# A Mamba cross-attention and expert block: expert bias carried by row 0 of the weights, softplus of two batch elements in PSUM, retuned task positions

## The chip, the cores and the metric

One NeuronCore of a Trainium2 chip runs the whole program. The metric is the device time of one execution in microseconds (us), the median of several runs. The profiled execution is one of them, with its own time.

## The reference, cut to what matters

Four batch elements of 256 tokens. A Mamba (selective scan) block reads the context, is gated by the normalized x and added to x. Then each token is normalized again and passed through its two best of eight experts.

```python
def ssm(hidden_states, z, ...):
    u = silu(causal_conv4(in_proj_w @ hidden) + conv_b)          # 256 channels
    dt_lo, Bm, Cm = split(x_proj_w @ u)                          # 8, 16, 16 rows
    delta = softplus(dt_proj_w @ dt_lo + dt_proj_b)
    for t in tokens:                                             # the scan
        state = state * exp(delta[t] * A) + (delta[t]*u[t]) * B[t]
        y[t] = state @ C[t]
    return (y + D * u) * silu(z)

def ffn(x, gate_w, gate_b, expert_w, expert_b):
    top = top_k(x @ gate_w + gate_b, 2)
    all_out = relu(x @ expert_w[e] + expert_b[e])  for e in 0..7
    return mean of the two chosen

x = x + tanh(g0) * ssm(ctx, layernorm(x))
x = x + tanh(g1) * ffn(layernorm(x))
```

## The kernel before

The scan is cut into 32 steps, eight for each batch element (`b` 0 to 3), and each step into two banks of 512 columns, so 64 banks `m` in all. For each bank TensorE spreads `delta` and `delta*u` over 128 partitions (`spread_unit`, tiles `delta_ps` and `du_ps`, L1067, or L1070 for the first four banks, which read `vals` directly instead of the DMA-shuffled `stack`), ScalarE takes the exponential (`exp_delta`, tile `da`, L632), VectorE multiplies by B (`make_dbu`, L843) and scans (`scan`, L852). For each step GpSimd multiplies the states by C (`scale_states`, L581) and TensorE sums them into `y_ps` (`sum_states`, L1111).

Everything else is a task with a bank at which each engine does its part, in order, after that bank's own work. Three tables set the banks. `PREPARE` (negative numbers, counted back from the element's first bank) holds the preparation of elements 1 to 3: projections into the two slots of PSUM called `work` (`dt_lo`, `b_rep`, `c_rep`, `dt0`, `dt1`), the softplus on ScalarE (`soft`) and VectorE (`delta`, lines L820 to L834), and the split of the result into three bf16 parts (`high` and `mid` on ScalarE, `rest` L499 and `low` L509 on GpSimd), each of which SyncE sends through DRAM into `stack` (`turn_parts`). `FINISH` holds what follows an element's scan (`gate`, `yt`, `residual`, `normalize`, `xt`, `logits`, `choose`), and `UNITS_FROM`, `UNITS_IN` place its 16 expert units, each one token tile times one expert. Elements 0 and 1 finish inside the loop, eight units of element 2 and all of element 3 in the tail behind the scan.

An expert unit is three matmuls into a `work` slot: the bias, as `ones` times three bf16 rows (L1152), and two halves of the weights (L1154). ScalarE then does relu times mask (L736). The bias rows are made on GpSimd at the start (L477 to L486) and moved by DMA. For units 1 to 14 of element 3 VectorE adds the bias instead (`add_bias`, L921, from rows that SyncE repeats over the partitions), which also frees the slot, and ScalarE does relu in SBUF (L732). VectorE adds the result onto x1 (`onto`, L969).

The scan restarts at each strip because column 0 of `delta` is set to 1e30 (L834), whose exponential is 0.

Of the kernel before, what the change touches and what calls it, by code (L numbers as in the profile page):

```python
# [25 lines left out]
P = 128  # L26
NB = 4
# [21 lines left out]
RESET = 1.0e30  # L49
A_LEAST = 1e-27  # L50
# [15 lines left out]
for _name, _n in (("conv_w", H * DC), ("conv_b", H), ("dt_b", H), ("a_log", H * NK * NJ), ("d", H), ("g", 2),  # L66
                  ("gate_b", NE), ("gate_w", 2 * NE), ("iota", NE), ("power", NB * H)):
    COLS[_name] = slice(_at, _at + _n)
    _at += _n
# [8 lines left out]
    (("dt_lo", -16), ("b_rep", -16), ("c_rep", -15), ("dt0", -14), ("dt1", -15), ("soft", -14), ("delta", -12), ("high", -11), ("rest", -11), ("mid", -9), ("low", -8)),  # L78
    (("dt_lo", -27), ("b_rep", -25), ("c_rep", -23), ("dt0", -22), ("dt1", -22), ("soft", -21), ("delta", -18), ("high", -17), ("rest", -17), ("mid", -12), ("low", -8)),
    (("dt_lo", -26), ("b_rep", -25), ("c_rep", -24), ("dt0", -23), ("dt1", -22), ("soft", -20), ("delta", -18), ("high", -17), ("rest", -17), ("mid", -12), ("low", -10)),  # L80
# [8 lines left out]
FINISH = ((("gate", 4), ("yt", 4), ("residual", 6), ("normalize", 8), ("xt", 9), ("logits", 10), ("choose", 13)),  # L89
          (("gate", 4), ("yt", 5), ("residual", 6), ("normalize", 7), ("xt", 8), ("logits", 9), ("choose", 10)),  # L90
          (("gate", 2), ("yt", 4), ("residual", 5), ("normalize", 7), ("xt", 8), ("logits", 9), ("choose", 10)))
UNITS_FROM = (14, 14, 10, 14)
# [4 lines left out]
FINISH_BEHIND = (1, 2, 10, 11)  # L97
AHEAD_OF_C = ('low',)
# [95 lines left out]
SCHEDULE = schedule()  # L194


def flamingo_block(nc, ctxt, inpt, xpt, dtwt, vecs, ident_in, pick_in, gather_in, direct_in, x_in, ew_in, eb_in, out):
    es = ExitStack()
    with es:
# [24 lines left out]
        eb = sb("eb", [P, NE * DI // P])  # L224
# [70 lines left out]
        ones_made, eb_split, eb_cleared = sem("ones_made"), sem("eb_split"), sem("eb_cleared")  # L295
# [18 lines left out]
        dve_step, skip_made = sem("dve_step"), sem("skip_made")  # L314
# [83 lines left out]

        block = es.enter_context(nc.Block())

        @block.sync
        def _(sp):
# [9 lines left out]
            sp.dma_start(ident[:], ident_in).then_inc(ld_sel, 16)  # L412

# [828 lines left out]
```

## Time and profile before

| | |
|---|---|
| median of three runs | 202.4 us (202.22 to 204.39) |
| profiled execution | 201.7 us, span 199.9 us |
| busy | PE 175.3, VectorE 174.8, ScalarE 127.2, GpSimd 122.4 us |
| mean granted TensorE clock | 0.878 |

The span is the profiled part of the execution, and 1.8 us of the time lie around it. No engine is busy all the time, so a share of the span says little; each stretch has to be looked at alone: the start (to 30 us), element 0 and 1 (to 92 us), element 2 and 3 (to 167 us) and the tail.

### The profile page before, as it was taken

Reading aid. Unit: us, or ns where it says so; the run is one execution under the profiler, and the core shown is the slowest. Engines: PE = TensorE matmul, PEld = TensorE weight load, DVE = VectorE, ACT = ScalarE, POOL = GpSimd, SP = SyncE. Lnnn points to the kernel's source line nnn. Section 1 sums busy time; section 2 is a strip of 40 time slices with the busy share of each in tenths; the row PEclk is TensorE's granted clock in tenths of the full one; section 3 lists DMA queues with packets and bytes.
Section 4 is the critical chain, followed back from the end, with each engine's and each line's share of the span. In section 5 each row is a group of like instructions: output and inputs, shape, how many; then the busy total and the mean of one; then the engine's idle time right before and its main releaser. Section 6 shows DMA issues by size and latency. Waiting matters only on the chain.

```text
span 199.9 us, 3015 instructions
## 1 busy us (share of the span) xinstructions
PE 175.3 (88%) x984; PEld 100.6 (50%) x984; DVE 174.8 (87%) x300; ACT 127.2 (64%) x282; POOL 122.4 (61%) x95
## 2 busy tenths in 40 slices
PE   8699996469865889899898999999999999899993
PEld 7269761024220134433465556566565666677761
DVE  0795999999999999969999979988898796699994
ACT  2487669998945445866578486567578473334552
POOL 0051339559964957976799999999999591200000
PEclk9999996559755558965899999999999999999999
DMA  5900334923511021050010417400000000001020
GB/s 190 352 17 3 92 92 134 358 68 105 160 50 52 0 71 37 1 156 0 3 56 0 107 43 183 144 0 0 0 3 2 0 0 5 0 26 50 28 84 26
DMA packets 18368, 13.49 MB, mean 67 GB/s; under 512 B 1864, under 2 KB 17712, under 8 KB 18224
## 3 DMA queue, kind: packets, MB, share of 16 engines
q1 hardware_dynamic: 17024, 12.19, 20.3%
q10 hardware_dynamic: 1328, 1.10, 1.8%
q8 instruction: 8, 0.13, 0.3%
q14 instruction: 8, 0.07, 0.1%
HBM read 9.08 MB, written 4.19 MB: 66 GB/s over the span
## 4 chain that ended last, share of the span: by engine, by line
PE 30%; POOL 20%; DVE 19%; issue 15%; ACT 8%; DMA 6%; POOLq 1%; SPq 1%; DVEq 0%; ACTq 0%
PE work L1154 10%; POOL state L581 9%; DVE state L852 7%; DVE du_ps L843 4%; DMA ctx<-ctxt 3%; PE du_ps L1067 3%; PE y_ps L1111 3%; PE du_ps L1035 3%; ACT da L632 2%; PE delta_ps L1067 2%; PE work L1051 2%; POOL vals_rest L499 2%; ACT gate_z L647 2%; DVE x L969 2%; DVE relus L921 2%
## 5 line engine op out<-in xcount | busy, mean ns | idle before, releaser
L581 POOL TENSOR_TENSOR state<-state,c_rep 128x1024 f32<-128x1024 f32 x31 | 73.3, 2373 | 17.8 <-DVE state L852 17.6
L852 DVE TENSOR_TENSOR_SCAN state<-da,du_ps 128x512 f32<-128x512 f32 x64 | 77.3, 1210 | 0.1
L632 ACT ACTIVATE da<-delta_ps,a_neg 128x256 f32<-128x256 f32 x128 | 53.2, 472 | 18.9 <-PE delta_ps L1067 14.8
L1154 PE MATMUL work<-ew,xnt 128*128 128x256 f32 x256 | 64.8, 385 | 0.4
L843 DVE TENSOR_TENSOR du_ps<-du_ps,b_rep 128x512 f32<-128x512 f32 x64 | 43.6, 682 | 7.2 <-PE du_ps L1067 5.7
L1154 PEld LDWEIGHTS work<-ew,xnt 128*128 128x128 f32 x256 | 44.6, 193 | 9.8 <-DVE relus L921 2.0
L736 ACT ACTIVATE relus<-work,mask 128x256 f32<-128x256 f32 x50 | 23.8, 475 | 31.2 <-PE work L1154 25.4
L1067 PE MATMUL du_ps<-stack,spread 96*128 96x512 bf16 x60 | 27.4, 457 | 11.4 <-DVE state L852 9.5
L1067 PE MATMUL delta_ps<-stack,spread 96*128 96x512 bf16 x60 | 27.5, 459 | 0.0
L1111 PE MATMUL y_ps<-state,gather 128*32 128x256 f32 x256 | 23.6, 451 | 0.0
L1067 PEld LDWEIGHTS du_ps<-stack,spread 96*128 96x128 bf16 x60 | 6.3, 104 | 29.9 <-DVE state L852 17.0
L1051 PE MATMUL work<-u,w_xp 128*128 128x256 f32 (+1 forms) x48 | 13.5, 409 | 1.9 <-ACT u L638 1.9
L499 POOL TENSOR_TENSOR vals_rest<-vals,parts 128x1024 f32<-128x1024 f32 (+1 forms) x5 | 8.7, 1740 | 9.6 <-ACT parts L692 9.6
L1152 PE MATMUL work<-eb_rows,ones 128*128 128x256 bf16 x50 | 13.9, 279 | 0.2 <-ACT xnt L716 0.2
L1111 PEld LDWEIGHTS y_ps<-state,gather 128*32 128x32 f32 x256 | 5.6, 116 | 15.2 <-issue 13.4
L732 ACT ACTIVATE relus<-relus,mask 128x256 f32<-128x256 f32 x14 | 7.1, 508 | 7.0 <-DVE relus L921 7.0
L509 POOL TENSOR_TENSOR parts<-vals_rest,parts 128x1024 bf16<-128x1024 f32 (+1 forms) x5 | 8.7, 1745 | 4.2 <-ACT parts L699 4.2
L1051 PEld LDWEIGHTS work<-u,w_xp 128*128 128x128 f32 (+1 forms) x48 | 7.2, 162 | 7.0 <-issue 2.6
L1152 PEld LDWEIGHTS work<-eb_rows,ones 128*128 128x128 bf16 x50 | 4.9, 97 | 10.8 <-issue 8.1
L1035 PE MATMUL du_ps<-ones 128*128 128x128 bf16 x118 | 8.8, 242 | 1.0 <-POOL ones L474 1.0
L806 DVE SCALAR_TENSOR_TENSOR conv<-delta_ps,vec,conv 128x510 f32<-128x510 f32 (+2 forms) x6 | 4.1, 742 | 6.3 <-ACT conv L621 6.2
L1035 PEld LDWEIGHTS du_ps<-ones 128*128 128x128 bf16 x118 | 8.2, 110 | 2.0 <-POOL ones L474 1.0
(104 smaller groups left out, 211.2 us busy)
## 6 DMA issues: line engine op xcount, KB each, us to landing
turn<-parts SPq DMA_DIRECT2D x9, 256.0 KB, 2.6
stack<-turn SPq DMA_DIRECT2D x18, 128.0 KB, 2.9
ew<-ew_in SPq DMA_DIRECT2D x1, 2048.0 KB, 8.0
xs<-x_in ACTq DMA_DIRECT2D x1, 1024.0 KB, 8.4
out<-x SPq DMA_DIRECT2D x8, 128.0 KB, 1.7
turn<-parts SPq DMA_DIRECT2D x6, 128.0 KB, 1.9
stack<-turn SPq DMA_DIRECT2D x12, 64.0 KB, 2.2
ctx<-ctxt SPq DMA_DIRECT2D x2, 256.0 KB, 4.5
```

What stands on the lines that cost most here:

```text
L499: nc.gpsimd.tensor_tensor(vals_rest[:, :, hs], vals[:, :, hs], parts[:, b % 2, 0, :, hs], ALU.subtract).then_inc(rest_done, 1)
L581: nc.gpsimd.tensor_tensor(strips, strips, c_wide, ALU.mult).then_inc(scaled, 1)
L632: ins = nc.scalar.activation(da[:, m % DA_RING, cols], delta_ps[:, m % 2, cols], ACT.Exp, scale=a_neg[:, at:at + 1])
L736: nc.scalar.activation(relus[:, tile % 2, e * DI:(e + 1) * DI], ps, ACT.Relu, scale=mask[:, b, unit // NE, e:e + 1]).then_inc(free_of("exp ...
L843: nc.vector.tensor_tensor(bank, bank, b_wide, ALU.mult).then_inc(dbu_done, 1)
L852: nc.vector.tensor_tensor_scan(state[:, m // NU % RING, cols], da[:, m % DA_RING, :], du_ps[:, m % DU_RING, :], 0.0, ALU.mult, ALU.add).th ...
L1035: nc.tensor.matmul(du_ps[:, DU_RING - 1, 0:P], ones[:], ones[:], start=True, stop=True)
L1051: ins = nc.tensor.matmul(ps[0:cols.stop - cols.start, :], w_xp[:, h, cols], u[:, b, h, :], start=(h == 0), stop=(h == H - 1))
L1067: return nc.tensor.matmul(bank, spread[:, k, :], stack[:, b % 2, which, strips, :], start=True, stop=True)
L1111: ins = nc.tensor.matmul(y_ps[j * STRIP:(j + 1) * STRIP, h, :], gather[:, k, :], state[:, i % RING, j * L:(j + 1) * L], start=False, stop= ...
L1152: nc.tensor.matmul(ps, ones[:], eb_rows[:, cols], start=True, stop=False)
L1154: ins = nc.tensor.matmul(ps, xnt[:, b, t, k, :], ew[:, k, cols], start=(k == 0 and rows), stop=(k == 1))
```

## The change

Each row of a normalized x sums to zero, so feature 0 is minus the sum of the others. The weights' row 0 is subtracted from all rows of `ew` and of the gate's weights, feature 0 of `xn` becomes the constant 1, and row 0 of `ew` then holds the expert bias, loaded by one DMA. The bias matmuls, `add_bias` and the repeated rows go. In their place SyncE loads row 0 repeated over the partitions (into `relus`, still unused then) and the weights in four parts, right behind its first loads, and GpSimd subtracts in four pieces of 128x1024: three ahead of `rest` of element 0's first half, one between it and its `low`.

Column 0 of `da` is set to zero once, `exp_delta` writes columns 1 to 255 of each strip, and the memsets of `vals` go. For elements 2 and 3 the result of the softplus' exponential, and what VectorE makes of it, stay in the two `work` slots, until ScalarE copies it to `vals` in `high`; `dt0` is put in slot 0. The tables of positions change.

```diff
 PREPARE = (
-    (("dt_lo", -16), ..., ("dt0", -14), ("dt1", -15), ("soft", -14), ("delta", -12), ("high", -11), ("rest", -11), ("mid", -9), ("low", -8)),
+    (("dt_lo", -16), ..., ("dt0", -15), ("dt1", -15), ("soft", -15), ("delta", -12), ("high", -10), ("rest", -12), ("mid", -8), ("low", -8)),
...
-UNITS_FROM = (14, 14, 10, 14)
+UNITS_FROM = (15, 14, 9, 14)
+SHIFT_PIECES = 4
+SHIFT_FIRST = (3, 1, 0, 0, 0)
...
+            sp.dma_start(first_rows, ew_in[0:1, 0, :].broadcast_to([P, NE * DI])).then_inc(ld_first, 16)
+            for n in range(2 * EW_PARTS):
+                k, cols = weights_part(n)
+                sp.dma_start(ew[:, k, cols], ew_in[:, k, cols]).then_inc(ld_ew[n], 16)
             turn_parts(0)
-            sp.dma_start(ew[:], ew_in).then_inc(ld_ew, 16)
+            sp.wait_ge(ew_shifted, SHIFT_PIECES)
+            sp.dma_start(ew[0:1, 0, :], eb_in).then_inc(ld_bias, 16)
...
+            def shift_weights(n):
+                if n == 0:
+                    pool.wait_ge(ld_first, 16)
...
+                pool.wait_ge(ld_ew[n * 2 * EW_PARTS // SHIFT_PIECES], 16)
+                nc.gpsimd.tensor_tensor(ew[:, k, cols], ew[:, k, cols], first_rows[:, cols],
+                                        ALU.subtract).then_inc(ew_shifted, 1)
...
-                    cols = slice(j * L, (j + 1) * L)
+                    cols = slice(j * L + 1, (j + 1) * L)
...
+                if in_psum(b):
+                    for h in range(H):
+                        nc.scalar.activation(vals[:, 0, h, :], exp_of(b)[:, h, :], ACT.Copy).then_inc(
+                            free_of(f"dt{h}", b), 1)
...
+                e = exp_of(b)[:, hs]
+                rest = e if in_psum(b) else sp_rest[:, hs]
+                link(nc.vector.scalar_tensor_tensor(out=rest, in0=sp_one[:, hs], scalar=-1.0, in1=e, op0=ALU.add,
+                                                    op1=ALU.subtract))
...
-                nc.vector.memset(vals[:, 0, hs, 0:1], RESET).then_inc(vals_done, 1)
...
-                rows = biased_by_vector(b, unit)
-                if not rows:
-                    nc.tensor.matmul(ps, ones[:], eb_rows[:, cols], start=True, stop=False)
                 for k in range(2):
-                    ins = nc.tensor.matmul(ps, xnt[:, b, t, k, :], ew[:, k, cols], start=(k == 0 and rows),
-                                           stop=(k == 1))
+                    ins = nc.tensor.matmul(ps, xnt[:, b, t, k, :], ew[:, k, cols], start=(k == 0), stop=(k == 1))
```

First place: GpSimd at the start, before, from its first own memset to the end of element 0's split (`vals_rest` is written by `rest`, `parts` by `low`).

```order
L474 MEMSET ones 128x128
L477 CAST ebp<-eb 128x16
L479 ISA
L479 TENSOR_TENSOR eb_rest<-eb,ebp 128x16
L481 CAST ebp<-eb_rest 128x16
L483 TENSOR_TENSOR eb<-eb_rest,ebp 128x16
L485 CAST ebp<-eb 128x16
L486 MEMSET eb_rows 128x2048
L499 TENSOR_TENSOR vals_rest<-vals,parts 128x2x256
L509 TENSOR_TENSOR parts<-vals_rest,parts 128x2x256
```

The same place after (`ew<-ew,relus` is a piece of the subtraction).

```order
L482 MEMSET ones 128x128
L483 MEMSET da 128x8
L485 MEMSET xn 128x2
L487 ISA
L487 TENSOR_TENSOR gate_w<-vec 128x16
L498 TENSOR_TENSOR ew<-ew,relus 128x1024 x3
L510 TENSOR_TENSOR vals_rest<-vals,parts 128x2x256
L498 TENSOR_TENSOR ew<-ew,relus 128x1024
L520 TENSOR_TENSOR parts<-vals_rest,parts 128x2x256
```

Three pieces now stand ahead of the first `rest` and one ahead of the first `low`.

Second place: TensorE from the transposes of element 3's `xn` (`xt`) to its end, before (`vec,xnt` is `logits`).

```order
L1128 MATMUL work<-ident,xn 128x128 x4
L1152 MATMUL work<-eb_rows,ones 128x256
L1154 MATMUL work<-ew,xnt 128x256 x2
L1138 MATMUL work<-vec,xnt 128x8 x4
L1152 MATMUL work<-eb_rows,ones 128x256
L1154 MATMUL work<-ew,xnt 128x256 x2
L1152 MATMUL work<-eb_rows,ones 128x256
L1154 MATMUL work<-ew,xnt 128x256 x2
L1152 MATMUL work<-eb_rows,ones 128x256
L1154 MATMUL work<-ew,xnt 128x256 x2
L1152 MATMUL work<-eb_rows,ones 128x256
L1154 MATMUL work<-ew,xnt 128x256 x30
```

The same place after, to its end.

```order
L1142 MATMUL work<-ident,xn 128x128 x4
L1165 MATMUL work<-ew,xnt 128x256 x2
L1153 MATMUL work<-gate_w,xnt 128x8 x4
L1165 MATMUL work<-ew,xnt 128x256 x34
UNCONDITIONAL_BRANCH
```

Behind `logits` stood three units of element 2 and 16 of element 3 (one more row with the last unit follows before); now 34 matmuls, 17 units, so one of element 2 is left. Two moved into the loop.

Third place: ScalarE around element 1's softplus and the gates of z (`gate_z`), before.

```order
L670 ACTIVATE sp_abs<-work,vec 128x256
L671 ACTIVATE sp_relu<-work,vec 128x256
L632 ACTIVATE da<-delta_ps,a_neg 128x256 x2
L670 ACTIVATE sp_abs<-work,vec 128x256
L671 ACTIVATE sp_relu<-work,vec 128x256
L680 ACTIVATE sp_exp<-sp_abs 128x512
L682 ACTIVATE sp_one<-sp_exp 128x512
L684 ACTIVATE sp_ln<-sp_one 128x512
L632 ACTIVATE da<-delta_ps,a_neg 128x256 x4
L642 ACT_TABLE_LOAD
```

The same place after.

```order
L694 ACTIVATE sp_abs<-work,vec 128x256
L696 ACTIVATE sp_relu<-work,vec 128x256
L694 ACTIVATE sp_abs<-work,vec 128x256
L696 ACTIVATE sp_relu<-work,vec 128x256
L706 ACTIVATE sp_exp<-sp_abs 128x512
L708 ACTIVATE sp_one<-sp_exp 128x512
L710 ACTIVATE sp_ln<-sp_one 128x512
L654 ACTIVATE da<-delta_ps,a_neg 128x255 x6
L664 ACT_TABLE_LOAD
```

The exponentials of bank 4 moved from between the two halves to behind the whole softplus.

## Rows read from the trace of the kernel before

**Rows 1.** The page: TensorE's granted clock in tenths, 40 slices of 5 us

```profile
PEclk9999996559755558965899999999999999999999
```

**Rows 2.** 130 to 150 us: busy us of PE, PEld, VectorE, ScalarE, GpSimd; clock

```profile
130.00:150.00 20.00, 19.57 (x124) 12.28 (x123) 17.80 (x26) 12.84 (x30) 18.93 (x16) 1.00 0.00 1
```

**Rows 3.** Groups of instructions: busy us, mean ns, idle before and its releaser

```profile
L1154 PE MATMUL work<-ew,xnt 128*128 128x256 f32 x256 | 64.8, 385 | 0.4
L843 DVE TENSOR_TENSOR du_ps<-du_ps,b_rep 128x512 f32<-128x512 f32 x64 | 43.6, 682 | 7.2 <-PE du_ps L1067 5.7 <-issue 1.0 <-PE du_ps L1070 0.3
L499 POOL TENSOR_TENSOR vals_rest<-vals,parts 128x1024 f32<-128x1024 f32 x3 | 6.4, 2129 | 0.9 <-ACT parts L692 0.9
```

**Rows 4.** The tail: start us, us, engine, line, tiles

```profile
176.99 0.95 PE L1138 MATMUL work<-vec,xnt 128*128 128x8 f32 x8
178.79 0.28 PE L1152 MATMUL work<-eb_rows,ones 128*128 128x256 bf16 x1
180.75 0.27 PE L1152 MATMUL work<-eb_rows,ones 128*128 128x256 bf16 x1
180.86 14.63 PE L1154 MATMUL work<-ew,xnt 128*128 128x256 f32 x60
195.43 1.03 PE L1154 MATMUL work<-ew,xnt 128*128 128x256 f32 x4
179.94 0.18 DVE L911 TENSOR_TENSOR mask<-mask 128x16 f32<-128x16 f32 x1
```

**Rows 5.** VectorE's softplus beside GpSimd, elements 1 and 2

```profile
32.48 5.11 POOL L581 TENSOR_TENSOR state<-state,c_rep 128x1024 f32<-128x1024 f32 x2
34.11 1.27 DVE L820 SCALAR_TENSOR_TENSOR sp_rest<-sp_one,sp_exp 128x512 f32<-128x512 f32 x1
35.41 2.72 DVE L823 TENSOR_TENSOR sp_rest<-sp_ln,sp_rest 128x512 f32<-128x512 f32 x1
57.10 1.65 DVE L820 SCALAR_TENSOR_TENSOR sp_rest<-sp_one,sp_exp 128x512 f32<-128x512 f32 x1
61.05 0.70 DVE L843 TENSOR_TENSOR du_ps<-du_ps,b_rep 128x512 f32<-128x512 f32 x1
```

**Rows 6.** The start, in order of time

```profile
15.94 0.43 DVE L820 SCALAR_TENSOR_TENSOR sp_rest<-sp_one,sp_exp 128x256 f32<-128x256 f32 x1 [1.25 <-ACT sp_one L682]
17.80 0.06 DVE L834 MEMSET vals<- 128x1 f32 x1
18.86 1.08 PE L1070 MATMUL du_ps<-vals,direct 128*128 128x256 f32 x4
22.34 1.16 POOL L509 TENSOR_TENSOR parts<-vals_rest,parts 128x512 bf16<-128x512 f32 x1 [1.93 <-ACT parts L699]
...
24.18 2.31 SPq L434 DMA_DIRECT2D stack<-turn  x4
...
29.42 0.39 PE L1067 MATMUL du_ps<-stack,spread 96*128 96x512 bf16 x1
30.69 0.67 DVE L843 TENSOR_TENSOR du_ps<-du_ps,b_rep 128x512 f32<-128x512 f32 x1
```

**Rows 7.** DMA: KB and us to landing; rate (last column) of loads and repeated rows

```profile
stack<-turn SPq DMA_DIRECT2D x12, 64.0 KB, 2.2
...
ew<-ew_in SPq DMA_DIRECT2D x1, 2048.0 KB, 8.0
...
9.00:10.00 1.00, 1.00 (x8) 0.43 (x7) 1.00 (x3) 0.91 (x2) 0.00 (x0) 1.00 0.94 342
10.00:11.00 1.00, 1.00 (x21) 1.00 (x19) 1.00 (x2) 1.00 (x2) 0.77 (x4) 1.00 0.23 79
122.00:123.00 1.00, 1.00 (x9) 0.80 (x6) 1.00 (x2) 0.41 (x2) 1.00 (x2) 1.00 0.85 242
```

**Rows 8.** A wait in element 1, and ScalarE's exponentials near the gates of z

```profile
87.80 0.70 DVE L843 TENSOR_TENSOR du_ps<-du_ps,b_rep 128x512 f32<-128x512 f32 x1 [1.51 <-PE du_ps L1067]
30.27 0.86 ACT L632 ACTIVATE da<-delta_ps,a_neg 128x256 f32<-128x256 f32 x2
```

More of the change, by code:

```diff
@@ L48 @@
 EPS = 1e-5
-RESET = 1.0e30
-A_LEAST = 1e-27
 PAIR = 2
@@ L191, in schedule, with in_psum, in_slots @@
     return at
-SCHEDULE = schedule()
+def in_psum(b):
+    return b >= 2
+def in_slots(at):
+    slots = {"yt": NT, "xt": NT, "dt_lo": 1, "b_rep": 1, "c_rep": 1, "dt0": 1, "dt1": 1, "logits": 1, "expert": 1}
+    used = len(FIRST)
+    for tasks in at:
+        for place in range(len(tasks)):
+            if tasks[place][0] == "dt0" and in_psum(tasks[place][1]) and used % WORK:
+                tasks[place:place + 2] = tasks[place + 1], tasks[place]
+            used += slots.get(tasks[place][0], 0)
+    return at
+SCHEDULE = in_slots(schedule())
 def flamingo_block(nc, ctxt, inpt, xpt, dtwt, vecs, ident_in, pick_in, gather_in, direct_in, x_in, ew_in, eb_in, out):
@@ L382, in await_read, with exp_of @@
             eng.wait_ge(work_free[k % WORK], k // WORK + 1)
+        def exp_of(b):
+            if not in_psum(b):
+                return sp_exp[:]
+            assert order["dt0", b] % WORK == 0 and abs(order["dt1", b] - order["dt0", b]) == 1
+            return work[:, :, 0:L]
         def free_of(*item):
@@ L460, in _ @@
                         turn_parts(task[1])
-                    if task[0] == "gate" and task[1] == NB - 2:
-                        repeat_bias()
                     if task[0] in ("combine", "finish"):
@@ L582, in scale_states @@
                                         ALU.mult).then_inc(scaled, 1)
+            shifts = [range(sum(SHIFT_FIRST[:n]), sum(SHIFT_FIRST[:n + 1])) for n in range(len(SHIFT_FIRST))]
             for n in range(len(halves_of(0))):
+                for piece in shifts[2 * n]:
+                    shift_weights(piece)
                 rest(0, n)
+                for piece in shifts[2 * n + 1]:
+                    shift_weights(piece)
                 low(0, n)
+            for piece in shifts[-1]:
+                shift_weights(piece)
             pool.wait_ge(z_vars, 1)
@@ L599, in _ @@
                     scale_states(i)
+                for n, step in enumerate(SHIFT_STEPS):
+                    if step == i:
+                        shift_weights(sum(SHIFT_FIRST) + n)
                 for task in SCHEDULE[NU * i] + SCHEDULE[NU * i + 1]:
```

159 lines of the change are left out of this document (66 added, 93 removed).

## The prediction

> **What bounds the kernel now.** I read the granted clock first, then the busy time by stretch, then the order of time in the places the edits touch. The clock [rows 1] is at its upper level of 2.4 GHz (9) up to 30 us, mostly at 1.2 GHz (5) from 35 to about 90 us, and full from 100 us to the end. In the first part TensorE waits for others, and a matmul saved there saves little. Later, from 130 to 150 us, the view by stretch [rows 2] shows TensorE busy 19.57 of 20.00 us, more than VectorE (17.80). VectorE's multiply by B is where the wait shows: 5.7 us of its idle time end with TensorE's `du_ps` [rows 3]. So elements 2 and 3 are bound by TensorE with VectorE close behind, the tail by TensorE behind the gate's `logits` matmul, and the part before 90 us by VectorE.
>
> **A unit's price.** The last unit's four weight instructions take 1.03 us from first start to last end [rows 4], of which the last one alone is 0.385 [rows 3], so they start 0.215 apart and a unit without a bias costs 0.87 us of TensorE. With it, two units take 180.75 - 178.79 = 1.96 [rows 4], 0.98 each. A bias matmul on the path is worth 0.11 us at full clock, not the 0.27 that its row shows.
>
> **The tail.** Before, `logits` starts at 176.99 and the last matmul ends at 195.43 + 1.03 = 196.46: 19.47 us for `logits`, three units of element 2 and sixteen of element 3. Fifteen of the latter start between 180.86 and 195.43 at 14.57 / 15 = 0.97 each, though they have no bias matmul: VectorE's bias add frees the slot there, and it has two operations for each unit. After, ScalarE's relu frees the slot, VectorE has one operation, and 0.87 holds. `logits` (0.81), one unit of element 2 and two of element 3 reach 180.4. The third needs the first one's slot, whose relu waits for the mask, ready at 179.94 + 0.18 = 180.12 [rows 4]; VectorE's order ahead of it is as long as before. With a relu of 0.5 and two hand-overs the third starts at 180.8, and 14 units end at 180.8 + 14 x 0.87 + 0.17 = 193.15. **Minus 3.3 us.** Four units stand between the last `spread` and element 3's `y_ps` sums in both versions, 4 x 0.11: **minus 0.4.**
>
> **Elements 2 and 3 in the loop.** From the first wait of VectorE there (119 us) to the last spread, TensorE runs 25 units before, and 27 after (element 0 starts a bank later, element 2 a bank earlier and denser). 25 x 0.98 - 27 x 0.87 = **minus 1.0.** It could not be more than VectorE's 5.7 us of waits, nor less than zero, as long as the sums of GpSimd keep up. Element 3's `c_rep` (0.9 us) comes into the loop ahead of this stretch, where VectorE has no wait; I count nothing for it, and 0.9 if that cover is gone.
>
> **Softplus in the slots.** For element 1, VectorE's L820 and L823 took 1.27 and 2.72 us while GpSimd ran two operations without a pause [rows 5]; for element 2, L820 took 1.65. Without such a neighbour one takes 0.69. Both read two operands from SBUF. The scan's multiply by B, with one operand in PSUM, takes 0.682 in the mean of 64 [rows 3], beside a GpSimd that is busy 18.93 of 20.00 us [rows 2]. So element 2's four operations, 57.10 to 61.05, become four of 0.7 and their gaps, 2.95: **minus 1.0.** Element 3 shows no such loss. The two copies that ScalarE adds are at most the 0.86 of two exponentials [rows 8], twice, and hide in ScalarE's idle time; if not, 0.9 each. Slots held from `dt0` to `high` could hold back units; none is placed there, `c_rep` having been moved behind. The memsets cost 0.06 each [rows 6]; three are on VectorE's path: **minus 0.2.** 255 columns for 256 in `da` change nothing that I can price: one of 128 operations takes between 0 and a few ns more or less.
>
> **Positions.** VectorE waits 1.51 us in the scan of element 1, at 87.80 [rows 8], behind `logits`, `dt1` and `c_rep` on a TensorE at half clock. After, `c_rep` has gone, but the second `dt` waits for the slot of `logits`, which VectorE frees at `choose`. Between 0 and 1.2 saved; **minus 0.5.** ScalarE now runs element 1's whole softplus before one more pair of exponentials (0.86, [rows 8]), which VectorE's scan needs, and the gates of z follow: between 0 and 0.9 lost, **plus 0.5.** SyncE's turn of the parts is not moved past anything but five DMA issues, which are done before its first wait ends. The bias DMA stands behind the first turn and waits for the pieces, but SyncE has nothing else to do until element 1.
>
> **The start.** This is the unknown. GpSimd's four pieces are each as large as the `rest` of a later element, 2.13 us [rows 3]. The first loads end at about 10.2 (342 GB/s, and 79 KB left in the next us, [rows 7]). Behind them 1 MB of repeated row needs 3.1 us at that rate, or 4.3 at the 242 of the repeated bias rows; the first part of `ew` 1.5 more. The 2 MB of `ew` took 8.0 to land, 6.1 of it transfer, so up to 1.9 must be added: the first piece starts between 14.8 and 17.9. VectorE's softplus of element 0 runs from 15.94 to 17.8 [rows 6], four operations with two SBUF operands each, and TensorE's first spread, at 18.86, waits for it with 1.0 us in hand.
>
> Early end: all four wait, and pieces and operations alternate as in [rows 5]: 15.8 + 3 x 2.13 + 4 x 0.43 = 23.9 instead of 17.8, less the 1.0 in hand, **5.1 us** late. Late end: they pass, but then `rest` and `low` of element 0, through at 23.5 [rows 6], must wait for 4 x 2.13 from about 17.5, and with about 1.16 for each of the two end at 17.5 + 8.5 + 2.3 = 28.4 at the latest, 4.9 us later. Of that some is in hand: SyncE's issues behind `low` end at 24.18 + 2.31 = 26.49 [rows 6], and with 2.2 to landing [rows 7] `stack` is there at 28.7, 0.7 before bank 4's spread at 29.42; that takes 0.39, and VectorE uses it only at 30.69 [rows 6], another 0.9. 4.9 - 1.6 = **3.3 us** late. I take **plus 3.4**, close to the late end, since a first piece after 16.4 lets VectorE's first operations pass, and more than half of the landing times lie there.
>
> The rows give 342 GB/s. The Trainium skill ("SBUF — State Buffer", The DMA setup-cost knee) fits a transfer as about 2 us and its bytes at 436 GB/s. By that the first piece starts some 1 us earlier, nearer to the full alternation, the start would cost 4.1 and the sum be 0.7 us higher; no row here shows that rate while several loads run.
>
> **Sum.** The profiled execution took 201.7 us (span 199.9 and 1.8 around it). 201.7 - 3.3 - 0.4 - 1.0 - 1.0 - 0.2 - 0.5 + 0.5 = 195.8; with the start, 199.2. The median of the runs is 0.7 above that execution, so the forecast on its scale is **199.9 us**, 1.2% below 202.4.
>
> **Rivals.** (a) The start is free: the pieces fall into GpSimd's idle time ahead of its first `rest` and hold up nobody. For it speaks that idle time; against it the 8.5 us of pieces and the landing. 195.8 + 0.4 + 0.7 = 196.9 us.
>
> (b) Slower: the alternation at the start in full, 5.1 us, TensorE idle from 18.9 to 24 and its clock at 1.2 GHz, as it went after 30 us when TensorE had gaps [rows 1]; the spreads of bank 0 then take twice their 1.08 less overlap, 1.7 more in all; and the second half's softplus, behind the first scan, meets the fourth piece, 2.1 more. 195.8 + 8.9 + 0.7 = 205.4 us. It decides if the first part of `ew` lands before 15.9 and the next two within 2.5 us each. The stretched rows [rows 5] speak for it, the slow rate of repeated rows [rows 7] against.
>
> The Trainium skill ("SBUF — State Buffer", Who interferes with whom) calls the pair of ports that VectorE and GpSimd share an exclusive lock, held for a whole instruction, so whoever starts first blocks the other. That is what would make (b) out of an early landing, and the stretched L820 and L823 [rows 5] agree.
>
> (c) The gains do not come: TensorE's time in the loop is eaten by the two denser units and `c_rep`, waits for the two slots stay, and 1.0, 0.5 and half of the softplus' 1.0 vanish. 199.9 + 2.0 = 201.9 us. For it speaks that TensorE's own waits in the loop are for slots; against it that the tail does not depend on that.
>
> **How the numbers follow.** Forecast 0.50 (its own range 198 to 201.5), (a) 0.22, (b) 0.13, (c) 0.15. A change under 1% (200.4 to 204.4) can hardly be told from none. Faster: 0.65 of the forecast's range and (a), 0.55. Slower: most of (b), 0.11. The rest, 0.34. The range 196.6 to 203.8 leaves out the lower part of (a) and most of (b).
>
> **What would show it.** In the changed profile: units 0.87 apart behind `logits`, 17 of them; no wait over 0.7 in the softplus of elements 2 and 3; L820 to L832 of element 0's first half long, or its `low` late; the first spread later than 18.86 and bank 4's later than 29.42. The prediction is wrong if the start shows no delay at all, if the clock falls before 30 us, or if units in the loop do not come closer together.

## The result and the profile after

The changed kernel took 206.4 us (median of six runs, 205.7 to 207.1), the kernel before 202.4: a ratio of 1.019, interval 1.014 to 1.024. It is slower, where faster was forecast. Medians are over all runs; ratios and intervals leave out the runs that the record marks as slow. The profiled execution has a span of 204.8 us against 199.9.

The start of each bank's scan (L852 before, L882 after) tells where the 4.9 us arise. The table gives the start before, and how much later it is in the changed kernel and in five of the experiments below; the last row is the end of the last matmul. Two neighbouring rows of a column differ by what the banks between them lost.

| bank | before, us | after | late | late_u2 | late_old | late_e3 | late_sbuf |
|---|---|---|---|---|---|---|---|
| 0 | 22.31 | +6.36 | +0.17 | +1.32 | +1.39 | +0.62 | +1.14 |
| 13 | 54.27 | +7.36 | +1.04 | +2.79 | +2.93 | +2.00 | +2.62 |
| 15 | 61.66 | +6.18 | -0.14 | +1.61 | +1.75 | +0.83 | +5.63 |
| 27 | 85.08 | +5.84 | -0.49 | +1.00 | +1.14 | +0.23 | +5.25 |
| 36 | 105.82 | +7.46 | +1.12 | +1.21 | +2.34 | -1.29 | +7.93 |
| 43 | 122.48 | +6.88 | +0.54 | +0.63 | +1.76 | +1.47 | +7.35 |
| 53 | 141.94 | +6.90 | +0.56 | +0.65 | +1.38 | +1.09 | +7.38 |
| 62 | 164.38 | +8.91 | +2.57 | +0.36 | +0.26 | +0.80 | +9.39 |
| end | 196.46 | +5.08 | -1.26 | -1.76 | -1.89 | -1.31 | +5.57 |

So the start lost 6.36, banks 27 to 36 lost 1.6, banks 53 to 62 lost 2.0, the tail gave back 3.8, and the stretches between gave back 1.1 together. Each column is one execution, and kernels with the same start (late to late_sbuf) differ by up to 1.2 us at bank 0, so the differences down a column say more than its level.

Three rows of the page of the changed kernel, 40 slices of 5.1 us: granted clock, busy share of the DMA engines, and their rate. The clock falls in the fifth and sixth slices, before 30 us, where [rows 1] has none; the loads run at 411 GB/s in the third, not at the 342 and 242 of [rows 7].

```profile
PEclk9999879755975569995569999999999999999999
DMA  6995022300172026100107200000000000000220
GB/s 179 361 411 212 26 74 80 106 27 0 54 199 57 0 89 179 43 0 0 53 0 202 61 0 0 0 3 0 0 0 0 5 0 0 5 0 26 77 77 26
```

The start of the changed kernel in order of time answers to [rows 6].

```profile
15.29 7.34 POOL L498 TENSOR_TENSOR ew<-ew,relus 128x1024 f32<-128x1024 f32 x3 [11.64 <-DMA ew<-ew_in]
16.65 1.28 DVE L849 SCALAR_TENSOR_TENSOR sp_rest<-sp_one,sp_exp 128x256 f32<-128x256 f32 x1 [1.25 <-ACT sp_one L708]
17.97 2.46 DVE L852 TENSOR_TENSOR sp_rest<-sp_ln,sp_rest 128x256 f32<-128x256 f32 x1
20.46 2.45 DVE L859 TENSOR_TENSOR vals<-sp_relu,sp_rest 128x256 f32<-128x256 f32 x1
22.94 0.43 DVE L864 TENSOR_TENSOR vals<-vals,u 128x256 f32<-128x256 f32 x1
23.51 1.12 PE L1082 MATMUL du_ps<-vals,direct 128*128 128x256 f32 x4 [3.91 <-DVE vals L864]
24.27 1.02 DVE L1013 TENSOR_SCALAR a_neg<-a_exp 128x32 f32<-128x32 f32 x1
24.45 1.89 PE L1082 MATMUL delta_ps<-vals,direct 128*128 128x256 f32 x4
25.22 2.35 POOL L498 TENSOR_TENSOR ew<-ew,relus 128x1024 f32<-128x1024 f32 x1
28.67 1.21 DVE L882 TENSOR_TENSOR_SCAN state<-da,du_ps 128x512 f32<-128x512 f32 x1
...
29.80 0.40 DVE L849 SCALAR_TENSOR_TENSOR sp_rest<-sp_one,sp_exp 128x256 f32<-128x256 f32 x1
```

GpSimd runs three pieces back to back from 15.29 on. VectorE's four operations, 0.42 or 0.43 each before, take 1.28, 2.46, 2.45 and 0.43 and end at 23.37 instead of 17.74. The first spread comes 4.65 late. TensorE, idle for 3.91 us, then runs the next four matmuls in 1.89 instead of 1.03, and the first scan is 6.36 late. The second half's L849 (29.80) is as short as ever: the fourth piece had ended.

The tail answers to [rows 4].

```profile
185.43 0.95 PE L1153 MATMUL work<-gate_w,xnt 128*128 128x8 f32 x8
186.24 15.30 PE L1165 MATMUL work<-ew,xnt 128*128 128x256 f32 x68
```

Behind `logits` stand 17 units in 15.30 us, 0.90 each in the mean. A pause for the mask is in that: from 190.30 to 201.58 ScalarE starts 14 relus, one for each unit, 0.87 apart. From the start of `logits` to the end of the last matmul it is 201.54 - 185.43 = 16.11 us, where it was 19.47.

The middle and the last banks of the scan hold rows that the forecast had not seen. First banks 31 to 34, then 58 to 62.

```profile
100.20 0.59 PE L1079 MATMUL du_ps<-stack,spread 96*128 96x512 bf16 x1 [2.85 <-DVE state L882]
...
103.84 1.91 PE L1165 MATMUL work<-ew,xnt 128*128 128x256 f32 x4
106.22 0.70 DVE L873 TENSOR_TENSOR du_ps<-du_ps,b_rep 128x512 f32<-128x512 f32 x1 [0.74 <-PE du_ps L1079]
107.06 1.13 PE L1165 MATMUL work<-ew,xnt 128*128 128x256 f32 x4
```

```profile
162.37 1.97 PE L1165 MATMUL work<-ew,xnt 128*128 128x256 f32 x8
163.42 1.26 POOL L570 TENSOR_TENSOR relus<-relus 128x512 f32<-128x512 f32 x1
163.44 1.27 DVE L935 CAST top_f<-top_at 128x4 f32<-128x4 uint32 x1
165.78 1.99 PE L1165 MATMUL work<-ew,xnt 128*128 128x256 f32 x8 [0.43 <-ACT relus L763]
168.03 0.70 DVE L873 TENSOR_TENSOR du_ps<-du_ps,b_rep 128x512 f32<-128x512 f32 x1 [1.08 <-PE du_ps L1079]
170.44 1.99 PE L1165 MATMUL work<-ew,xnt 128*128 128x256 f32 x8
172.69 0.70 DVE L873 TENSOR_TENSOR du_ps<-du_ps,b_rep 128x512 f32<-128x512 f32 x1 [1.13 <-PE du_ps L1079]
```

In the middle TensorE sat idle for 2.85 us while VectorE did element 3's softplus, and ran its first units afterwards at half clock (1.91 for the four matmul instructions of a unit, which take 1.03 at full clock), ahead of spreads for which VectorE then waited 0.74. In the last banks pairs of units (x8) stand ahead of a spread, and VectorE waits 1.08 and 1.13. All of VectorE's waits for `du_ps` were 5.7 us in [rows 3]; they are 8.2 now.

### The profile page after: what moved, and what is told of

It reads as the page before. It is cut to its first block, busy times and chain, and to the rows that moved or that the text cites. A ratio compares the mean times of both kernels' runs of the same rounds, so it can differ in the third digit from the quotient of the medians.

```text
span 204.8 us, 2888 instructions
## 1 busy us (share of the span) xinstructions
PE 171.1 (84%) x934; PEld 100.1 (49%) x934; DVE 175.0 (85%) x281; ACT 128.9 (63%) x286; POOL 127.3 (62%) x96
## 4 chain that ended last, share of the span: by engine, by line
PE 49%; DVE 27%; issue 11%; ACT 8%; DMA 2%; POOL 1%; POOLq 1%; SPq 0%; DVEq 0%; ACTq 0%
PE work L1165 21%; DVE state L882 11%; PE du_ps L1079 5%; PE y_ps L1123 5%; DVE du_ps L873 5%; ACT da L654 4%; PE delta_ps L1079 4%; PE work L1063 3%; DVE conv L833 3%; PE du_ps L1082 2%; PE delta_ps L1082 2%; DVE sp_rest L849 2%; DMA ctx<-ctxt 2%; DVE sp_rest L852 2%; DVE vals L859 2%
## 5 line engine op out<-in xcount | busy, mean ns | idle before, releaser
L882 DVE TENSOR_TENSOR_SCAN state<-da,du_ps 128x512 f32<-128x512 f32 x64 | 77.3, 1209 | 1.0 <-ACT da L654 1.0
L654 ACT ACTIVATE da<-delta_ps,a_neg 128x255 f32<-128x255 f32 x128 | 52.7, 470 | 20.5 <-PE delta_ps L1079 15.2
L1165 PEld LDWEIGHTS work<-ew,xnt 128*128 128x128 f32 x256 | 46.5, 191 | 16.6 <-issue 6.9
L763 ACT ACTIVATE relus<-work,mask 128x256 f32<-128x256 f32 x64 | 30.2, 473 | 32.9 <-PE work L1165 28.5
L1079 PE MATMUL du_ps<-stack,spread 96*128 96x512 bf16 x60 | 26.9, 448 | 18.1 <-DVE state L882 16.3
L1079 PE MATMUL delta_ps<-stack,spread 96*128 96x512 bf16 x60 | 26.9, 448 | 0.9 <-ACT da L654 0.9
L1123 PE MATMUL y_ps<-state,gather 128*32 128x256 f32 x256 | 23.1, 444 | 0.0
L498 POOL TENSOR_TENSOR ew<-ew,relus 128x1024 f32<-128x1024 f32 x4 | 9.7, 2441 | 11.6 <-DMA ew<-ew_in 11.6
L510 POOL TENSOR_TENSOR vals_rest<-vals,parts 128x1024 f32<-128x1024 f32 (+1 forms) x5 | 8.7, 1739 | 6.5 <-ACT parts L724 6.5
L981 DVE SCALAR_TENSOR_TENSOR x<-relus,half_tanh,x 128x256 f32<-128x256 f32 x16 | 7.7, 483 | 2.1 <-ACT relus L763 1.8
L1079 PEld LDWEIGHTS delta_ps<-stack,spread 96*128 96x128 bf16 x60 | 6.3, 105 | 5.5 <-ACT da L654 1.9
```

The lines of the kernel that those rows point to most:

```text
L498: nc.gpsimd.tensor_tensor(ew[:, k, cols], ew[:, k, cols], first_rows[:, cols], ALU.subtract).then_inc(ew_shifted, 1)
L654: ins = nc.scalar.activation(da[:, m % DA_RING, cols], delta_ps[:, m % 2, cols], ACT.Exp, scale=a_neg[:, at:at + 1])
L763: nc.scalar.activation(relus[:, tile % 2, e * DI:(e + 1) * DI], ps, ACT.Relu, scale=mask[:, b, unit // NE, e:e + 1]).then_inc(free_of("exp ...
L882: nc.vector.tensor_tensor_scan(state[:, m // NU % RING, cols], da[:, m % DA_RING, :], du_ps[:, m % DU_RING, :], 0.0, ALU.mult, ALU.add).th ...
L1079: return nc.tensor.matmul(bank, spread[:, k, :], stack[:, b % 2, which, strips, :], start=True, stop=True)
L1123: ins = nc.tensor.matmul(y_ps[j * STRIP:(j + 1) * STRIP, h, :], gather[:, k, :], state[:, i % RING, j * L:(j + 1) * L], start=False, stop= ...
```

## Experiments

All times are medians, with the recorded ratio to the kernel before on the same chip and its interval. That ratio is not the quotient of the two medians; they differ by up to 0.6%.

**late.** The pieces are moved into the scan.

```diff
-SHIFT_FIRST = (3, 1, 0, 0, 0)
+SHIFT_FIRST = (0, 0, 0, 0, 0)
-SHIFT_STEPS = ()
+SHIFT_STEPS = (5, 8, 10, 11)
...
             turn_parts(0)
-            sp.wait_ge(ew_shifted, SHIFT_PIECES)
-            sp.dma_start(ew[0:1, 0, :], eb_in).then_inc(ld_bias, 16)
...
                         turn_parts(task[1])
+                        if task[1] == 2:
+                            sp.wait_ge(ew_shifted, SHIFT_PIECES)
+                            sp.dma_start(ew[0:1, 0, :], eb_in).then_inc(ld_bias, 16)
```

> The four pieces stand in GpSimd's scan steps 5, 8, 10 and 11 (after the first is 55 us) instead of ahead of element 0's rest and low, and the bias row's DMA goes behind the third turn of the parts; nothing else differs from the changed kernel. Theory A (GpSimd's running pieces hold up VectorE's softplus, which delays the first spread by 4.65 us, and the idle TensorE falls to half clock, which costs another 1.71 until the first scan): L849 to L864 of element 0's first half take 0.43 each again, the first spread stands at 18.9 to 19.6, the first scan at 22.3 to 23.0, and the time falls by 5 to 6 us from 206.4, to about 200.9. Rival B (the 3 MB of loads on the queue ahead of the turn delay the start): first spread and first scan stay where they are in the changed kernel (23.51 and 28.67), time 206. Rival C (GpSimd has no free time in the scan, and the pieces cost there what they cost at the start): first scan at 22.3 to 23.0, but the scans of banks 10 to 26 fall back by 4 us, time 205.

Measured: 199.4 us, 0.984 (0.980 to 0.989). Theory A holds, B and C fall; the time fell by 7.0 us, more than the 5 to 6 expected. In order of time, the start, and one piece in the scan beside element 2's softplus, which now has an operand in PSUM:

```profile
16.07 0.42 DVE L850 SCALAR_TENSOR_TENSOR sp_rest<-sp_one,sp_exp 128x256 f32<-128x256 f32 x1 [1.25 <-ACT sp_one L709]
19.02 1.08 PE L1083 MATMUL du_ps<-vals,direct 128*128 128x256 f32 x4
22.48 1.21 DVE L883 TENSOR_TENSOR_SCAN state<-da,du_ps 128x512 f32<-128x512 f32 x1
...
56.94 2.36 POOL L499 TENSOR_TENSOR ew<-ew,relus 128x1024 f32<-128x1024 f32 x1
57.15 0.69 DVE L853 TENSOR_TENSOR work<-sp_ln,work 128x512 f32<-128x512 f32 x1
57.88 0.69 DVE L860 TENSOR_TENSOR work<-sp_relu,work 128x512 f32<-128x512 f32 x1
```

The first scan is back at 22.48, and VectorE's operations take 0.69 beside a running piece. The pieces cost the scan nothing that the table shows: bank 15 to 27 goes from -0.14 to -0.49.

**one_column.** Each piece is cut to one column.

```diff
-                cols = slice(part * width, (part + 1) * width)
+                cols = slice(part * width, part * width + 1)
```

> Each of the four pieces is cut to one column, so the weights stay unshifted but for four columns (the expert results differ); loads and order stay. Theory A: the first scan at 22.3 to 23.0 and about 200.5 us, some tenths below the kernel with the late pieces. Rival B (loads): the first scan stays at 28.7, time 206. What lies between this run and the one with late pieces is what the pieces cost in the scan.

Measured: 200.3 us, 0.989 (0.984 to 0.993), first scan at 23.08, a span within 0.2 us of late's (198.7 and 198.5). Its median is 0.9 above late's, where some tenths below were expected; its first scan came 0.6 later. The loads, in place and time as in the changed kernel, are not what cost the 6 us.

**small_pieces.** The same work in 16 pieces.

```diff
-SHIFT_PIECES = 4
-SHIFT_FIRST = (3, 1, 0, 0, 0)
+SHIFT_PIECES = 16
+SHIFT_FIRST = (12, 4, 0, 0, 0)
```

> Sixteen pieces of 128x256 in place of four of 128x1024, twelve ahead of the first rest and four ahead of its low: the same work on GpSimd, split finer. Theory A in the form that a VectorE operation waits for the end of the piece that is running, whatever is left of it: each of L849, L852, L859 waits for up to one piece of about 0.6 us instead of 2.03, the four operations end near 20.6 instead of 23.37 and the first spread stands near 20.8; bank 4 gains less, since rest and low still stand behind all the pieces: 203 to 204 us. Rival D (VectorE and GpSimd share the bandwidth of SBUF, so that it counts how much GpSimd moves and not in which pieces): L849 to L859 as long as before (1.28, 2.46, 2.45), first spread at 23.5, time 206.4 or more.

Measured: 201.5 us, 0.998 (0.995 to 1.001).

```profile
14.78 8.99 POOL L498 TENSOR_TENSOR ew<-ew,relus 128x256 f32<-128x256 f32 x12 [11.16 <-DMA ew<-ew_in]
16.91 0.94 DVE L849 SCALAR_TENSOR_TENSOR sp_rest<-sp_one,sp_exp 128x256 f32<-128x256 f32 x1 [1.25 <-ACT sp_one L708]
17.88 0.83 DVE L852 TENSOR_TENSOR sp_rest<-sp_ln,sp_rest 128x256 f32<-128x256 f32 x1
18.75 0.83 DVE L859 TENSOR_TENSOR vals<-sp_relu,sp_rest 128x256 f32<-128x256 f32 x1
19.62 0.83 DVE L864 TENSOR_TENSOR vals<-vals,u 128x256 f32<-128x256 f32 x1
20.60 1.10 PE L1082 MATMUL du_ps<-vals,direct 128*128 128x256 f32 x4 [0.74 <-DVE vals L864]
```

Each operation waits some 0.4 us now, a part of one small piece, where it waited 2.03. GpSimd moves as much as before, so it is the length of the running piece that counts, as the first form of theory A has it; D falls. The gain is larger than expected (4.9 us for some 2.9): the first scan came at 24.07.

**busy_pe.** Dummy matmuls fill TensorE's idle time at the start.

```diff
-BUSY_THEN = 16
+BUSY_THEN = 72
```

> Fifty-six more dummy matmuls on TensorE behind c_rep of element 0 (72 in place of 16, 0.066 us each), which fill its idle time up to the first spread at 23.5; the pieces stay at the start. Theory A, second half (1.71 us of the start's 6.36 are half clock after the idle time): the spreads of bank 0 take 1.1 each again in place of 1.9, the first scan comes at about 27.0, the time falls by 1 to 1.7 us, to about 205. Rival E (the clock is not what sets the first scan, or bank 4 waits for the stack anyway): first scan earlier by less than 0.5, time 206.4.

Measured: 204.0 us, 1.010 (1.007 to 1.013), where the changed kernel has 1.019.

```profile
18.50 4.18 PE L1047 MATMUL du_ps<-ones 128*128 128x128 bf16 x72
23.19 1.10 PE L1082 MATMUL du_ps<-vals,direct 128*128 128x256 f32 x4 [0.50 <-DVE vals L864]
24.12 1.03 PE L1082 MATMUL delta_ps<-vals,direct 128*128 128x256 f32 x4
26.92 1.21 DVE L882 TENSOR_TENSOR_SCAN state<-da,du_ps 128x512 f32<-128x512 f32 x1
```

VectorE's three operations are stretched as in the changed kernel (0.97, 2.46 and 2.47), and the first spread comes at 23.19, but at 2.4 GHz the next four matmuls take 1.03, and the first scan stands at 26.92 instead of 28.67. Of these 1.75 us, 0.32 lie ahead of the first spread, as the pieces began 0.35 earlier in this execution. From the first spread to the first scan it takes 3.73 instead of 5.16 (3.45 before): 1.43 us were the clock's. The second half of theory A holds, E falls. Banks 31 to 36 lose 1.2 us instead of 2.5, TensorE's clock being up a slice of the page earlier there than in the changed kernel.

**late_u0, late_u2.** Start of the units of element 0 or of element 2, on top of late.

```diff
-UNITS_FROM = (15, 14, 9, 14)
+UNITS_FROM = (14, 14, 9, 14)      late_u0
+UNITS_FROM = (15, 14, 10, 14)     late_u2
```

> The kernel with the late pieces (199.4 us), with the units of element 0 from bank 14 of element 1 on, as before the change, instead of 15. In the late kernel the scans of banks 31 to 36 fall back by 2.36 us against the kernel before, while TensorE is at half clock; its units begin at bank 32, 1.5 to 2 banks later than before. Theory F (the units' dense matmuls bring the clock back, and the later units bring it back later): the clock rises some 3 us earlier, the scan of bank 36 comes 1 to 2 us earlier, and the time falls to about 198. Rival G (the loss there is the denser work itself: c_rep at bank 33 and y_ps sums among half-clock units, and an earlier unit only puts more half-clock matmuls ahead of the spreads): no gain, 199.4 or up to 1 us more.

> The kernel with the late pieces, with the units of element 2 from bank 10 on, as before the change, instead of 9: two units less in the loop, two more in the tail. Theory H (two more units ahead of spreads are what costs the last ten banks 2.0 us against before; TensorE is their bound): the last scan comes 1.5 to 2 us earlier, the tail is 2 x 0.87 = 1.7 us longer, and the time stays within 0.5 us of 199.4. Rival I (the last ten banks lose by yt's later place and by VectorE's cast beside a GpSimd operation, 0.96 and 0.87 us, not by the units): the last scan moves by less than 0.7, the time rises by 1 to 1.7 us.

late_u0 took 200.6 us, 0.993 (0.991 to 0.996): no gain. Banks 27 to 36 lose 1.1 (from +0.73 to +1.87), the earlier unit's 1.61 us, partly at half clock, being paid at once; theory F falls. late_u2 took 199.6, 0.985 (0.981 to 0.989), though its first scan was 1.15 us later than late's: banks 53 to 62 go from +0.65 to +0.36, where late lost 2.0, and all of VectorE's waits for `du_ps` are 4.9 us instead of late's 8.1. The tail has two units more and ends 0.5 us earlier than late's. H holds: two units moved into the loop cost there what they save in the tail, and more.

late_u2 shows something else that was not asked. Up to bank 56 it has the same tasks as late, and yet banks 27 to 36 lose 0.2 in it and 1.6 in late. TensorE's clock came back at another moment: its granted clock is 0.76 from 98 to 100 us, full from some 99.0 on and so 1.8 us behind the scan of bank 31 (97.15); in late it is 0.52, full from some 99.9 on, 3.9 us behind that scan (96.03). The first unit took 1.15 us there, and VectorE's next multiply waited for no spread, where the changed kernel shows 1.91 and a wait of 0.74.

```profile
98.72 1.15 PE L1166 MATMUL work<-ew,xnt 128*128 128x256 f32 x4
100.28 0.67 DVE L874 TENSOR_TENSOR du_ps<-du_ps,b_rep 128x512 f32<-128x512 f32 x1
```

The other kernels with `UNITS_FROM` of 15 for element 0 agree: what banks 31 to 36 lose grows with the time from bank 31's scan to the clock's return. It is 1.2 to 1.3 us at 1.5 to 1.8 us (busy_pe, late_sbuf, late_u2), 1.5 at 2.2 (best1), 2.0 at 3.1 (small_pieces), and 2.4 to 2.5 at 3.9 to 4.4 (late, one_column, the changed kernel, best2). So some 1.2 us of the loss hang on when the clock comes back. The earlier unit of late_u0 is to be held against late_u2, with the clock back 1.8 us behind bank 31 in both: 1.1 lost instead of 0.2.

**late_sbuf.** The softplus of elements 2 and 3 back in SBUF, on top of late.

```diff
 def in_psum(b):
-    return b >= 2
+    return b >= NB
```

> The kernel with the late pieces, with the softplus of elements 2 and 3 in SBUF as before the change (no copies by ScalarE, the slots freed at once); the positions stay. Theory J (two operands in SBUF are what holds VectorE's softplus up beside GpSimd): L850 or L853 of element 2 or 3 take 1.2 to 2.7 us where GpSimd runs, bank 15's scan comes 0.8 to 1.2 us later than in the late kernel, time about 200.4. Rival K (at these positions GpSimd is idle or waits, and the slots win nothing): same time within 0.3 us.

Measured: 207.1 us, 1.026 (1.023 to 1.029).

```profile
58.25 2.78 POOL L499 TENSOR_TENSOR ew<-ew,relus 128x1024 f32<-128x1024 f32 x1
58.87 2.71 DVE L853 TENSOR_TENSOR sp_rest<-sp_ln,sp_rest 128x512 f32<-128x512 f32 x1
61.00 2.79 POOL L593 TENSOR_TENSOR state<-state,c_rep 128x1024 f32<-128x1024 f32 x1
61.62 2.72 DVE L860 TENSOR_TENSOR vals<-sp_relu,sp_rest 128x512 f32<-128x512 f32 x1
64.37 0.69 DVE L865 TENSOR_TENSOR vals<-vals,u 128x512 f32<-128x512 f32 x1
```

Where late's operations took 0.69, these take 2.71 and 2.72, each as long as GpSimd's running instruction lets it wait. From bank 13 to 15 the kernel loses 3.0 where late gains 1.2, and from bank 27 to 31 it loses 1.4 where late gains 0.75. J holds, at several times the size expected: these positions put the softplus beside a GpSimd without a pause.

**late_old.** Units of elements 0 and 2, and `yt` of element 2, where they were before the change.

```diff
-UNITS_FROM = (15, 14, 9, 14)
+UNITS_FROM = (14, 14, 10, 14)
...
-          (("gate", 2), ("yt", 5), ("residual", 5), ...
+          (("gate", 2), ("yt", 4), ("residual", 5), ...
```

> The kernel with the late pieces, with the units of elements 0 and 2 from banks 14 and 10 on, and yt of element 2 at bank 4, all three as before the change; PREPARE and the other positions stay new. If the effects of single positions add up: F's 1.5 us, H's nothing and 0.9 us of yt, time 197 to 198. If the positions only push the same TensorE work about (G and I): 199 to 200.

Measured: 198.4 us, 0.982 (0.979 to 0.986), the fastest of all, though not clear of late. It lies between the two expectations: banks 53 to 62 gain 1.1, 0.8 more than in late_u2, which is `yt`'s part and near the 0.9 expected; the unit of element 0 costs as it did in late_u0.

**late_e3.** Element 3's preparation and the units' starts as before the change; only element 2 has its softplus in the slots.

```diff
 def in_psum(b):
-    return b >= 2
+    return b == 2
...
-    (... ("c_rep", -15), ("dt0", -22), ("dt1", -22), ("soft", -22), ("delta", -20), ("high", -19), ... ("low", -16)),
+    (... ("c_rep", -24), ("dt0", -23), ("dt1", -22), ("soft", -20), ("delta", -18), ("high", -17), ... ("low", -10)),
```

> The kernel with the late pieces, with element 3's preparation as it was before the change (its softplus in SBUF, all its positions old, c_rep of element 3 included) and the units of elements 0 and 2 from banks 14 and 10 on, as before; element 2 keeps its softplus in the slots. Against the kernel before, the scans lose 1.6 us between banks 27 and 36 in the late kernel and 1.2 us in the one with these old unit positions. Theory O (before, two half-clock units ran beneath VectorE's softplus of element 3; now the softplus holds both slots, stands ahead of them, and the half-clock units lie on the path behind it): the loss between banks 27 and 36 falls to 0.3 or less, two units stand beneath the softplus again, and the time is 197.5 to 198.3. Rival P (the loss is the clock's, which comes back when it does, or c_rep's four matmuls at bank 33): banks 27 to 36 lose 1 us or more again, 198.4 to 199.5.

Measured: 200.2 us, 0.984 (0.976 to 0.993), runs from 198.1 to 203.9. Element 3's softplus in order of time, and behind it the wait at bank 42:

```profile
92.58 0.71 DVE L850 SCALAR_TENSOR_TENSOR sp_rest<-sp_one,sp_exp 128x512 f32<-128x512 f32 x1
93.32 0.69 DVE L853 TENSOR_TENSOR sp_rest<-sp_ln,sp_rest 128x512 f32<-128x512 f32 x1
93.77 1.57 PE L1166 MATMUL work<-ew,xnt 128*128 128x256 f32 x4
95.61 1.03 PE L1166 MATMUL work<-ew,xnt 128*128 128x256 f32 x4
...
116.07 1.09 ACT L743 ACTIVATE xn<-x,bias,rstd 128x255 f32<-128x255 f32 x2 [1.54 <-POOL bias L541]
119.34 0.70 DVE L874 TENSOR_TENSOR du_ps<-du_ps,b_rep 128x512 f32<-128x512 f32 x1 [2.77 <-PE du_ps L1080]
```

One unit stands beneath element 3's softplus again, partly at half clock, the next right behind it at full clock, and VectorE's operations take 0.7 in SBUF, since GpSimd here does small work on the masks. Banks 27 to 36 gain 1.5 us where late loses 1.6, so rival P's loss of 1 us or more did not come. That fits theory O, but does not separate the cover from the clock: the granted clock is 0.83 from 94 to 96 us, so it was back before the scan of bank 31 (95.98).

The forecast time did not come, because banks 36 to 43 lose 2.8. GpSimd is busy 9.6 of the 10 us from 114 on and reaches element 1's `bias` at 115.84, no earlier than in the kernel before (115.91), though the scans had been 1.3 ahead. ScalarE waits 1.54 for that `bias`, TensorE's transposes stand behind it, and VectorE waits 2.77 for the spread. TensorE falls to half clock behind its idle time (0.50 from 120 to 122 us), where the kernel before had full clock, and that adds to the loss. So GpSimd takes the lead away again; that the changed positions of `rest` and `low` are what avoids this in late is likely, but no run here moved them alone.

**best1, best2, before_again.** late_u2 with element 1's softplus in the slots too (VectorE then waits for the first four banks' spreads before it writes element 1's `delta*u`) and `b_rep` of element 2 moved; the same with the loads behind the first turn; and the kernel before once more.

```diff
 def in_psum(b):
-    return b >= 2
+    return b >= 1
...
-    (("dt_lo", -25), ("b_rep", -25), ...
+    (("dt_lo", -25), ("b_rep", -23), ...
...
+            turn_parts(0)                                              best2
             sp.dma_start(first_rows, ew_in[0:1, 0, :].broadcast_to([P, NE * DI])).then_inc(ld_first, 16)
...
-            turn_parts(0)                                              best2
```

> The kernel with the late pieces and the units of element 2 from bank 10 on (199.6 us), and two edits more: the softplus of element 1 in the PSUM slots too, and b_rep of element 2 two banks later than its dt_lo instead of in the same bank (in the late kernel the scan of bank 9 falls back by 0.8 behind both at half clock). Theory J (two SBUF operands are what waits for GpSimd): element 1's L850 to L865 take 0.7 each, where the changed kernel's L849 took 2.51 beside two GpSimd operations; 1.8 us, and with 0.8 of bank 9 the time falls to 197 to 198. Rival L (VectorE's wait only moves: the copies and the exponentials of ScalarE, late behind the gates of z, set bank 5): 199 to 199.6.

> The same, with the 3 MB of loads (row 0 repeated, and the weights) issued behind the first turn of the parts instead of ahead of it. Rival M (the loads delay the first ones by 0.2 to 1.4 us, as the first scans of the kernels with them lie against the one profile of before): first scan within 0.2 us of 22.31, and 0.7 to 1.0 us off the time. Rival N (that is the spread of landing times from run to run): first scan between 22.3 and 23.5 as in the others, same time within 0.4 us.

> The kernel before, once more, for a second profile of its start. Under M the first scan stands at 22.3 again; under N it moves by up to 1 us.

best1 took 199.8 us, 0.986 (0.979 to 0.992). Element 1's operations take 0.67 to 0.70 each, and bank 5 gains 2.7 us, but bank 7 gives 2.0 of them back: ScalarE's gates of z (4.03 us) stand ahead of its exponentials. L holds, at bank 7 instead of 5. Moving `b_rep` left bank 9's loss (0.7). best2 took 200.0, 0.987 (0.981 to 0.994), its first scan at 22.56, against 22.71 in best1 and 22.67 in before_again (202.2 us, one run): no sign that the loads delay anything. The other kernels with early loads lie between 22.48 and 23.70, and what spreads them by 1 us stays open.

## Why the prediction was wrong

**The start** is the step that failed most. Its mechanism was the right one, pieces and operations alternating, but I took 3.4 us, "close to the late end", for what became 6.36. Three terms were mis-sized. The first piece was put between 14.8 and 17.9, and the later half of that taken; it began at 15.29 (14.78 to 15.29 in the runs that show it). A piece was priced at 2.13; the first three took 7.34, 2.45 each. I had the repeated row's load at the 342 or 242 GB/s of [rows 7], and loads queued behind one another ran at 411. The Trainium skill ("SBUF — State Buffer", The DMA setup-cost knee) fits a transfer as about 2 us and its bytes at 436 GB/s, and the trace stands near that rate; the sentence that gave 0.7 us more by it pointed the right way. The third term is the half clock behind TensorE's idle time: 1.71 us, of which busy_pe took 1.43 away. It was priced in rival (b) alone (at 1.7) and not in the sum, though the idle time was part of the forecast too.

**Rival (b)**, given 0.13, is what happened at the start: its condition was a first part before 15.9 and no gap behind it. Of its 8.9 us, 4.65 and 1.71 came; the 2.1 of the second half did not, as the fourth piece was over by then. The time is only 1.0 above its 205.4, and that is partly luck: the start lost 2.5 less than (b) has it, and the loop, which it let gain 1.0, lost 1.9.

**The loop** was the second step that failed. "25 x 0.98 - 27 x 0.87 = minus 1.0" counts TensorE's work as if only its sum mattered, and "nor less than zero" was no bound. From bank 42 to 62 the kernel lost 1.9. late_u2 shows most of the cause: a unit that is moved in stands whole ahead of a spread, and without the two units banks 53 to 62 gain 0.3 where late loses 2.0. `yt` of element 2, a bank later, cost 0.8 more (late_old); the sum had no term for it. Even without the two units, 25 bias matmuls at 0.11 should have saved 2.75, and banks 42 to 62 of late_u2 gained 0.4. Why so little of that comes is argued, not shown: they may lie beside waits of other engines. Rival (c), given 0.15, named the two denser units, but took away only the 1.0 of gain.

**The cover.** "Slots held from `dt0` to `high` could hold back units; none is placed there": true of the new order, and beside the point. Before, one unit ran under element 3's softplus (93.71 to 96.55) and the next right behind it, at full clock by then:

```profile
94.47 1.91 PE L1154 MATMUL work<-ew,xnt 128*128 128x256 f32 x4
95.86 0.69 DVE L832 TENSOR_TENSOR vals<-vals,u 128x512 f32<-128x512 f32 x1
96.91 1.03 PE L1154 MATMUL work<-ew,xnt 128*128 128x256 f32 x4
```

With the slots held they cannot, and TensorE idles there instead; I had only looked at what is placed there now, not at what was. Banks 27 to 36 lost 1.6 us, for which the forecast had no term. Some 1.2 of it hang on when the clock comes back, as late_u2 shows. With the old order of element 3 the stretch gains 1.5 (late_e3), with the clock back early as well; how much of that is the cover's stays open.

**What held.** The tail: minus 3.36 for minus 3.3, units 0.87 apart behind a pause for the mask, as forecast. The four units ahead of the last sums: minus 0.36 (8.91 to 8.55) for minus 0.4. Element 2's softplus: minus 1.18 from bank 13 to 15, for minus 1.0, and by the right mechanism, as late_sbuf shows. The stall at 87.8 fell from 1.51 to 0.86 (93.74 us), for minus 0.5. The exponentials of element 1 cost 0.87 at bank 4 for 0.5, and 0.90 came back at bank 5, so the plus 0.5 did not stay. What the memsets (minus 0.2) were worth no run here separates.

That VectorE waits for the end of the piece that is running is shown by late, small_pieces and late_sbuf together. The Trainium skill ("SBUF — State Buffer", Who interferes with whom) says that a VectorE instruction with two inputs in SBUF contends with a GpSimd instruction that reads SBUF, and that one with at most one does not, outside of what it calls 2-port perf modes. The runs agree: 2.72 against 0.69 us for the same operation beside GpSimd, with two operands in SBUF and with one. The cast and `a_neg` listed below have one operand and waited too; whether they ran in such a mode no run here shows.

## What to carry to other kernels

Before large work is put on GpSimd, list what VectorE does at that time with two SBUF operands: each such operation may wait for the whole GpSimd instruction, a chain of n waits n times, and what idles behind it can lose its clock as well. The same work cost nothing that shows in steps 5 to 11 of the scan (199.4 for 206.4 us), beside operations that read PSUM. A task that is moved in adds an obstacle ahead of what stands behind it, and may take away work that ran beneath a wait: price both, and not the engine's total. And where two kernels differ at a place at which TensorE's clock changes, compare when it came back before naming a cause.

## What the runs showed of the hardware

- Tiny operations with one tensor operand wait as well: the cast of 128x4 took 1.27 us beside GpSimd's 1.26 (163.44), and 0.17 with GpSimd idle (at 179.44 in the kernel before); the 128x32 `a_neg` 1.02 beside L510 (24.27), 0.16 before.
- GpSimd pays too: a piece took 2.36 us beside VectorE operations with an operand in PSUM (late), and 2.78 beside one with two in SBUF (late_sbuf).
- The scan with one operand in SBUF and one in PSUM took 1.19 to 1.22 us each of 64 times, with GpSimd running or not.
- TensorE's clock came back 1.5 to 4.4 us behind the same scan (bank 31) in kernels with nearly the same tasks there; VectorE's loss over the next five banks went with it, from 1.2 to 2.5 us.
